# Cross attention: each pair's folded weights two steps earlier in the order of the shared side bank

### What is the reference?

```
q_hk   = (hidden_q @ Wq.T).reshape(b, s, H, K)               # H = 16 heads, K = 128
q_big  = einsum('bshk,hkq->bshq', q_hk, w_kc_q)
q_r    = einsum('bshq,hqr->bhsr', q_big, W_qr)               # R = 64
k_r    = einsum('bld,hdr->bhlr', kv_rope, W_kr)
attn   = softmax(einsum('bhsr,bhlr->bhsl', q_r, k_r))
ctx_c  = einsum('bhsl,bld->bhsd', attn, kv_rope)
ctx_lat = einsum('bhsd,hkd->bshk', ctx_c, w_kc_kv)
out    = ctx_lat.reshape(b, s, H * K) @ Wo.T
```

### What was edited?

The step of the weights moves from 4m - 9 to 4m - 11, for pairs 2 to 7 of the first input. In step 4m - 11 with m >= 3 no other side task has its place. The load of the raw weights (6 steps ahead) and the store (2 steps behind) move along; the load for pair 3 is held at the first step of the loop, and that for pair 2 is still the one ahead of the loop.

```diff
             def weight_step(m):
-                return 4 * m - 9 if m >= 2 else ROUTED + m
+                return 4 * m - 11 if m >= 2 else ROUTED + m
...
                     for m in range(max(0, j // 4 - 3), min(PAIRS, j // 4 + 6)):
-                        if 2 <= m < XP and j == weight_step(m) - 6:
+                        if 2 < m < XP and j == max(FIRST, weight_step(m) - 6):
                             load_wq(m)
```

### Where does the old version spend its time?

The page is one execution under the profiler, slowest core; times in us unless marked ns, Lnnn a source line. Parts: engine busy times, 40 slices in busy tenths (PEclk is TensorE's granted clock), DMA queues, the critical chain, the costliest instruction groups (busy, mean ns, idle before and its releaser), DMA issues. The chain is left out here.

```text
span 1969.0 us, 25282 instructions
## 1 busy us (share of the span) xinstructions
PE 1840.8 (93%) x8708; PEld 1343.1 (68%) x8708; DVE 1314.6 (67%) x2725; ACT 989.7 (50%) x2084; POOL 855.1 (43%) x577
## 2 busy tenths in 40 slices
PE   5899879997698899899999999999899999999999
PEld 2444434443474677688878887888678888888887
DVE  7988999988514676677877877788644444444444
ACT  5888879886630555555555555565332121212121
POOL 0456556755010444555675576557323222222322
PEclk7999999999799899999999999999999999999999
DMA  5413121312822555465546554645210101010102
GB/s 172 120 58 97 50 77 54 102 52 84 315 101 67 160 177 145 140 169 151 149 137 196 150 145 134 192 143 163 102 36 17 32 17 33 17 32 17 33 0 86
DMA packets 84269, 202.95 MB, mean 103 GB/s; under 512 B 9648, under 2 KB 35504, under 8 KB 77360
## 3 DMA queue, kind: packets, MB, share of 16 engines
q1 hardware_dynamic: 82224, 194.19, 32.8%
q10 hardware_dynamic: 1920, 7.14, 1.0%
HBM read 119.77 MB, written 31.20 MB: 77 GB/s over the span
## 5 line engine op out<-in xcount | busy, mean ns | idle before, releaser
L1463 POOL TENSOR_SCALAR x_expo<-x_expo,x_rsums 128x512 f32<-128x512 f32 x256 | 401.5, 1575 | 361.7 <-DVE x_rsums L1738 360.2
L1634 ACT ACTIVATE x_expo<-x_score_ps,x_neg_max 128x512 f32<-128x512 f32 x256 | 176.6, 690 | 208.1 <-DVE x_neg_max L1733 208.0
L1997 POOL TENSOR_TENSOR f_z_low<-f_z,f_z_high 128x512 fp32r<-128x512 f32 x64 | 83.2, 1300 | 416.5 <-ACT f_z_high L2122 416.5
L2197 DVE SCALAR_TENSOR_TENSOR f_z<-f_up_ps,f_scale_now,f_silu 128x512 f32<-128x512 f32 x64 | 48.1, 752 | 306.3 <-PE f_up_ps L2046 306.1
L378 PEld LDWEIGHTS g_turn_ps<-ident,g_expo 128*128 128x128 f32 x1024 | 116.2, 145 | 161.6 <-DVE g_probs_t L585 124.8
L1812 DVE TENSOR_TENSOR x_probs_low<-x_turn_ps,x_probs_high 128x512 fp32r<-128x512 f32 x256 | 176.3, 689 | 56.3 <-ACT x_probs_high L1669 55.4
L476 ACT ACTIVATE g_expo<-g_expo,g_neg_max 128x512 f32<-128x512 f32 x256 | 182.8, 714 | 51.5 <-DVE g_neg_max L644 51.3
L378 PE MATMUL g_turn_ps<-ident,g_expo 128*128 128x128 f32 x1024 | 166.2, 290 | 35.3 <-DVE g_probs_t L585 31.1
L1570 PE MATMUL x_out_ps<-x_o_now,x_latent_high 128*128 128x512 f32 x512 | 192.1, 416 | 4.3 <-DVE x_res L1826 2.3
L585 DVE COPY g_probs_t<-g_turn_ps 128x512 f32<-128x512 f32 x256 | 174.7, 683 | 26.2 <-PE g_turn_ps L378 24.8
L1733 DVE TENSOR_REDUCE x_neg_max<-x_score_ps 128x1 f32<-128x512 f32 x256 | 169.7, 684 | 32.0 <-PE x_score_ps L1480 30.4
(11 more groups left out here) (274 smaller groups left out, 4184.5 us busy)
## 6 DMA issues: line engine op xcount, KB each, us to landing
x_k_stack<-x_made SPq DMA_DIRECT2D x128, 256.0 KB, 4.9
x_o_now<-o_split SPq DMA_DIRECT2D x24, 1024.0 KB, 5.1
g_neigh<-score_rows SPq DMA_DIRECT2D x64, 256.0 KB, 3.1
x_q_stack<-x_made SPq DMA_DIRECT2D x128, 128.0 KB, 2.3
x_w_now<-w_split SPq DMA_DIRECT2D x24, 640.0 KB, 4.2
o_split<-x_o_now SPq DMA_DIRECT2D x8, 1024.0 KB, 8.0
f_raw<-in_up_gate SPq DMA_DIRECT2D x16, 512.0 KB, 3.8
w_split<-x_w_now SPq DMA_DIRECT2D x8, 640.0 KB, 4.6
```

The costliest lines, as they stand in the source:

```text
L1463: pool.tensor_scalar(expo[:, n % NE, :], expo[:, n % NE, :], rsums[:, n % 8:n % 8 + 1], None, ALU.mult).then_inc(probs_ready, 1)
L1634: act.activation(expo[:, n % NE, :], score_ps[n % 2][:, :], ACT.Exp, bias=neg_max[:, n % 8:n % 8 + 1], accum_out=sums[:, n % 8:n % 8 + 1]) ...
```

### How long did it take before?

| | before |
| --- | --- |
| time, median of 3 | 1971.2 us (1968.13 to 1971.69) |
| profiled execution: time | 1970.83 us |
| profiled execution: span | 1969.0 us |
| TensorE busy (share of the span) | 1840.8 us (93%) |
| VectorE busy | 1314.6 us (67%) |
| ScalarE busy | 989.7 us (50%) |
| mean granted TensorE clock | 0.975 |

### What happened to the run time?

The kernel now needs 0.68% less time.

The changed kernel takes 1954.77 us (median of 7 runs, 1953.03 to 1962.31); the kernel before 1968.13 us (7 runs, 1967.02 to 1971.93; the three of the table before are among them). The ratio is 0.9932, 95% interval 0.9919 to 0.9945: 13.4 us saved, 10.8 to 15.9. The seven times of the changed kernel fall into two groups, four from 1953.03 to 1954.77 us and three from 1959.43 to 1962.31; by the means of the runs the saving is 12.2 us.

The account below looks back on a forecast made before the run. TensorE was taken as the limit in the cross attention's first input. Four places at 1.65 us (6.6), step 7's clock (0.8) and pair 3 (1.2) gave 8.6 us saved: 1962.6 us, 8 times in 10 between 1959.0 and 1967.0.

Parts of the forecast that it names:

- the price of the clock: Steps 7 and 1: half of step 7's 1.68 us excess returned, 0.8 us; step 1's weights priced at a clock of 0.75.
- pair 3's move: Weights from step 3 to step 1: 3.83 us removed, 1.75 to 3.5 us added, 1.2 us gained.
- pair 2's move: Prologue: the weights only change places with the second pair's keys while the prologue waits for transfers; worth nothing.
- Saving per place: Pairs of steps like 9 and 11: 14.86 us becomes 7.05 plus 6.15; about 1.65 us for each of four, 6.6 us.
- The clock given back in step 7: Step 7, at a clock of 0.85, ran 1.68 us longer than step 11; half returns without its wait, 0.8 us.
- The exit: Step 3, which has three tasks: the weights and the wait behind them take 3.83 us, which leaves.
- The entry into step 1: Step 1, at a clock of 0.75: the same weights will cost 1.75 to 3.5 us there.
- the forecast's reading: Cross attention's first input: TensorE is busy end to end, idling only where steps hold two side tasks; five waits, 7.1 us.
- The fear that the weights hold up the filling pipeline: Steps -2 to 2 at the halved clock: early weights give back 8 us, with store waits 1972 us; slower had chance 0.03.

### Why was the prediction right in direction and in its steady steps, and too small in its sum?

The main cause of the 13.4 us is the one that was forecast: in steps with two or three side tasks TensorE stood still until the weights' bank had been copied out, and the move puts each weights task into a step where the copying runs behind other matmuls. The waits for that copy fell from 7.1 us (five) to 0.7 us (one). In the two profiles the stretch that the change touches, from the prologue to the end of step 19, is 12.55 us shorter: 7.1 us less of idle TensorE, and 5.5 us because the same matmuls ran at a higher clock (0.99 for 0.95). Moving pairs 4 to 7 alone saved 8.9 us (5.1 to 12.6), moving pairs 2 and 3 alone 5.5 us (2.6 to 8.3), though the medians alone give 6.9 and 2.9.

The step of the prediction that failed is the price of the clock. The forecast gave back half of one clock fall, 0.8 us in step 7, priced pair 3's move at 1.2 us, from times at the clock of before, and put pair 2's move at nothing; in the compared traces these were a whole fall (1.68 us), 3.3 us and 0.7 us.

- **Saving per place (a pair of steps, one that gives the weights up and one that takes them in) at full clock, forecast 1.65 us: right.** Steps 9 and 11 together went from 14.86 to 13.18 us (1.68), with step 9 at 7.02 (forecast 7.05) and step 11 at 6.16 (6.15). Steps 8 to 19, three places, saved 4.95 us.
- **The clock given back in step 7, forecast 0.8 us: too small by half.** Step 7 had taken 1.68 us longer than step 11, at a clock of 0.85, and the forecast gave half of that to the wait; all came back, and steps 4 to 7 saved 3.65 us, not 2.45. A wait of 1.41 us is followed by a clock fall only sometimes. Over the five traced kernels that kept the four waits of steps 7, 11, 15 and 19 idle (the one before and four of the variants), 5 of the 20 steps ran 11.2 us at a clock near 0.85, the other 15 ran 9.6 at 1.00: one fall in an execution on average, and the trace of the kernel before had just that one. In the two traced kernels without the waits none of these steps fell. On this count the whole fall, 1.68 us, goes with the waits.
- **Pair 3 out of step 3 and into step 1, forecast 1.2 us: the term that was most mis-sized.** The exit was priced at 3.83 us by the weights and the wait alone; step 3 lost 4.36 us, since its output weights had run at the halved clock too (2.07 us, now 1.12); with pairs 2 and 3 moved alone they took 2.00 us behind one wait, so a second wait is not what decides it. The entry into step 1 was priced at 1.75 to 3.5 us; steps 1 and 2 grew by 1.09 us, since they ran at full clock after and at 0.77 and 0.84 before. With step 1 at full clock in both, weights there cost 1.4 us (9.64 us for the two steps against 8.25 in two kernels without them). The net is 3.3 us in the compared traces. Moving pair 3 alone saved 4.7 us (2.0 to 7.7).
- **Pair 2's move, forecast as nothing: 0.7 us in the traces.** The reason given, that the prologue waits for transfers, is not what the traces show: TensorE waited there 0.73 us for a copy out of the bank, and 1.15 us ahead of step 1's scores for the first exponentials, a wait that the forecast's reading (TensorE idles only in steps with two side tasks) leaves out. With pair 2's weights out of step -1, ScalarE starts the table load of these exponentials 0.11 us after the first score matmul (636.35) in place of 0.85 (641.40), and step 0 falls from 3.02 to 2.28 us; moved alone it shows the same 2.29, and the times can't tell it from nothing (0.999, 0.9975 to 1.0006). The table load, before, then after (start, us, instruction):

```profile
642.25 1.28 ACT L1634 ACT_TABLE_LOAD   x1
```

```profile
636.46 1.28 ACT L1634 ACT_TABLE_LOAD   x1
```

- **The fear that the weights hold up the filling pipeline (steps -2 to 2) at the halved clock: possible, not met.** When the same matmuls were added to step 1 with nothing taken away, the clock fell and they took 3.51 us (one run, 1975.73 us). In the three traces where pair 3's weights really stood in step 1 they took 1.89 us at full clock.

The sum by trace from step -3 to step 19 is 12.55 us: 4.95 + 3.65 + 3.95 (steps -3 to 3: 4.36 + 0.73 - 1.09, less 0.06 in the prologue, rounded). The forecast was 4.95 + 2.45 + 1.2 = 8.6. So pair 3's move brought 2.1 us more than forecast, steps 4 to 7 1.2 more, pair 2's move 0.7. The rest of the miss is the start: the forecast counted from a median of three runs, 1971.2 us, and over seven runs the kernel before took 1968.13 (later 1969.29 over 15 and 1969.01 over 23). Of the 7.8 us between 1962.6 and 1954.77, 3.1 are that, 4.8 the saving. Some of it is luck of the runs: three of the changed kernel's seven, at 1959.43 to 1962.31 us, lie only 0.3 to 3.2 us below the forecast, and the median fell into the faster group.

What stays open is why the clock holds in step 1 in one execution and falls in another. Neither added work there nor pair 2's place decides it. That idle waits bring the falls rests on 5 falls in 20 of these steps with the wait idle, against none in 12 without an idle wait (four filled with spare matmuls, eight with the weights moved), and on step 3's clock: 0.69 to 0.78 with three tasks and idle waits, 0.88 with one wait filled, 0.84 to 1.00 with two tasks. Against it stands step 24, which waits 1.41 us in all eight traces, at a clock of 1.00 each time. So it is likely, not proved, that idle waits bring the falls.

The Trainium skill's page "TensorE: Matmul & The Clock Gate", section "A second HAM failure mode: psum-queue depth-cycling", describes a kernel that cycles through PSUM banks, in which short idle gaps between groups of matmuls make the clock swing between its two levels. If waits on the one bank here do the same, an idle wait can cost more than its own length. The trace agrees for step 7, whose 1.41 us of waiting came with 1.68 us of slower matmuls at a clock of 0.85, and not for steps 11, 15 and 19 of the same trace, which waited as long at a clock of 1.00.

### What carries over to other kernels?

Where tasks share one bank through copies by other engines, a second task in a step makes the bottleneck engine wait for the whole round trip; spread over steps with free copying engines, it costs only its own matmuls. Price such a wait with what follows it: where the clock fell, the slower matmuls cost as much again (1.68 us behind 1.41), so take all of the observed fall into the sum, and read the price of the new place at the clock that it will have then, not at the old one. Set the forecast on several runs of the kernel before, since one median of three lay 2 to 3 us off.

### What did the runs show of the hardware?

The granted clock in identical code varied from execution to execution. Step 27 has the same instructions and the same wait of 2.50 us (for the copy of the last transposed input) in both kernels; this is before, then after:

```profile
817.76:826.69 8.93, 6.34 (x32) 4.55 (x31) 6.73 (x13) 4.11 (x9) 4.44 (x3) 1.00 0.01 4
```

```profile
800.08:810.62 10.54, 7.94 (x31) 5.91 (x30) 7.09 (x13) 4.22 (x9) 4.62 (x3) 0.84 0.01 3
```

Four of the eight traces took the short form, four the long one, 1.6 us apart: in a stretch of a single profile a saving of that size can be shown or hidden. Over a longer stretch it came out even here: from step 20 to the end all eight traces took 1194.0 to 1194.3 us, since the four with the short step 27 took 1.6 us more behind the last score matmul. The first 150 us, which no kernel here changes, ran at a mean clock of 0.90 before and 0.94 after, and 5.1 us lay between the two profiles ahead of the changed code. Over the eight traces the first query matmul behind the queries' copy started between 630.74 us (clock 0.94 in those first 150 us) and 638.47 us (0.89).

The Trainium skill's page "TensorE: Matmul & The Clock Gate", section "What's actually happening", says that the monitor behind the clock gate runs freely and does not restart with the kernel, so that the place where the clock first rises moves from run to run. The two lines of step 27 fit that, with a fall in place of a rise; no run here shows the monitor itself.
